# Attention: pair sums joined by accumulating DMAs, one set of sum products a block, and another order of SyncE's transfers

**Trace summary.** One profiled execution on the slowest core, in us unless ns is written; L12 is line 12 of the kernel. 1 busy time (PEld: TensorE's weight loads), 2 busy tenths in 40 slices (PEclk: granted clock), 3 DMA queues, 4 the chain that ended last, 5 costly groups with the idle time before them and its releaser, 6 DMA issues. The chain is left out here.

```text
span 3578.8 us, 54827 instructions
## 1 busy us (share of the span) xinstructions
PE 3402.0 (95%) x19242; PEld 1384.1 (39%) x19242; DVE 2510.4 (70%) x4050; ACT 2150.2 (60%) x2525; POOL 1656.2 (46%) x810
## 2 busy tenths in 40 slices
PE   6999996999999999999999999969869999799999
PEld 3444442233333333333333333324434444344444
DVE  7777774777777777777777777718754444467775
ACT  3444442577777777777777777646645555566664
POOL 0000001587887887887887887766641111100000
PEclk8999997899999999999999999989989999899999
DMA  5444544232332322322323323127854544566553
GB/s 198 162 173 165 178 149 118 67 88 67 89 83 71 91 77 76 91 71 82 91 66 87 89 64 92 47 91 281 291 193 195 199 188 176 234 245 241 233 211 117
DMA packets 218326, 494.60 MB, mean 138 GB/s; under 512 B 46306, under 2 KB 80226, under 8 KB 191338
## 3 DMA queue, kind: packets, MB, share of 16 engines
q1 hardware_dynamic: 205088, 441.92, 37.4%
q10 hardware_dynamic: 13056, 50.33, 3.5%
HBM read 255.18 MB, written 186.67 MB: 123 GB/s over the span
## 5 line engine op out<-in xcount | busy, mean ns | idle before, releaser
L896 DVE TENSOR_REDUCE p_half_max<-p_scores 128x1 f32<-128x512 f32 x2048 | 1287.1, 685 | 376.1 <-PE p_scores L1017 361.3
L862 POOL TENSOR_TENSOR p_pair_sum<-p_probT 128x1024 f32<-128x1024 f32 x512 | 1205.5, 2363 | 348.0 <-ACT p_probT L983 347.7
L983 ACT ACTIVATE p_probT<-p_scoresT 128x1024 f32<-128x1024 f32 x1024 | 1008.1, 1024 | 321.8 <-PE p_scoresT L1039 215.8
L1017 PE MATMUL p_scores<-p_kq 96*128 96x512 f16 x2048 | 700.2, 387 | 22.2 <-DMA p_kq<-p_hi_lo 22.0
L1036 PE MATMUL p_scoresT<-p_kq 106*128 106x512 f16 x2048 | 640.9, 379 | 5.4 <-ACT p_probT L983 5.3
L1045 PE MATMUL p_acc<-p_probT,p_v 128*32 128x512 f32 x4112 | 506.7, 599 | 0.0
L1017 PEld LDWEIGHTS p_scores<-p_kq 96*128 96x128 f16 x2048 | 190.4, 97 | 595.9 <-DVE p_half_max L896 342.4
L1453 PE MATMUL p_acc<-p_hi,all_win 128*128 128x512 f16 x1024 | 389.8, 381 | 12.6 <-POOL p_lo L1358 12.6
L1453 PE MATMUL p_acc<-p_lo,all_win 128*128 128x512 f16 x1024 | 389.6, 380 | 0.0
L1404 DVE TENSOR_REDUCE p_high<-p_g 128x1 f32<-128x2048 f32 x64 | 146.3, 2286 | 247.0 <-ACT p_g L1435 247.0
L1435 ACT ACTIVATE p_g<-p_acc,p_b_in,p_alpha 128x512 f32<-128x512 f32 x256 | 194.0, 778 | 173.9 <-PE p_acc L1453 173.8
(11 more groups left out here) (187 smaller groups left out, 4302.4 us busy)
## 6 DMA issues: line engine op xcount, KB each, us to landing
h_s<-p_g SPq DMA_DIRECT2D x64, 1024.0 KB, 3.9
p_h<-h_s SPq DMA_DIRECT2D x64, 1024.0 KB, 8.2
p_kq<-p_hi_lo SPq DMA_DIRECT2D x384, 128.0 KB, 2.4
p_x<-x SPq DMA_DIRECT2D x33, 1024.0 KB, 8.9
p_oT<-oT_s SPq DMA_DIRECT2D x36, 512.0 KB, 4.6
p_raw<-xnT_s SPq DMA_DIRECT2D x17, 1024.0 KB, 6.6
p_recip<-recip_s SPq DMA_DIRECT2D x65, 256.0 KB
p_ctx<-ctxT SPq DMA_DIRECT2D x16, 1024.0 KB, 6.9
```

The costliest lines, as they stand in the source:

```text
L862: pool.tensor_tensor(pair_sum[:, p, j:j + 2, :], probT[:, p % 2, j:j + 2, 0, :], probT[:, p % 2, j:j + 2, 1, :], ALU.add).then_inc(s_pre, 2)
L896: dve.tensor_reduce(half_max[:, par, j * 4 + n // 2, n % 2:n % 2 + 1], scores[:, u % 3, :], axis=AX.X, op=ALU.max, negate=True).then_inc(s ...
L983: act.activation(probT[:, p % 2, j, :, :], scoresT[:, j % 2, :, :], ACT.Exp).then_inc(s_exp, 1)
L1017: pe.matmul(scores[:, u % 3, :], kq[par][0:QK, 1, j, (blk % 2 * 4 + qt) * P:(blk % 2 * 4 + qt + 1) * P], kq[par][0:QK, 0, j, half * CH:(ha ...
```

**Starting point.**

| what | value |
|---|---|
| median of 3 runs | 3581.16 us (3581.12 to 3582.08) |
| profiled execution, its own time | 3580.61 us |
| its span | 3578.8 us |
| mean granted TensorE clock | 0.974 |
| TensorE busy | 3402.0 us (95%) |
| VectorE busy | 2510.4 us (70%) |
| ScalarE busy | 2150.2 us (60%) |
| GpSimd busy | 1656.2 us (46%) |

**Computes.**

```python
logits = jnp.einsum('bhqd,bhkd->bhqk', qh, kh) / jnp.sqrt(PROJ_DIM)
tril = jnp.tril(jnp.ones((S, S)))
logits = logits + jnp.log(tril * 1e-09 + 1e-09)
attn = jax.nn.softmax(logits, axis=-1)
out = jnp.einsum('bhqk,bhkd->bhqd', attn, vh)
```

**Patch.** GpSimd writes the pair sums of p = 0 and 2 to `pair_sum` and those of p = 1 and 3 to `quad_sum`, which now has a copy for even and for odd blocks. It then issues two DMAs of its own in each block (1 MB each) that add `pair_sum` onto `quad_sum`. TensorE multiplies the two results with ones in a single set of eight products, in the next block at p = 3. With that there is one copy of the sums by ScalarE a block, one transfer out and one back, and no addition by VectorE; the reciprocals are made and used a block later. ScalarE writes acc straight into `oT` and GpSimd normalises in place; `scaled` is gone, since ScalarE scales `raw` in place. SyncE issues the twelve transfers of a pair's split parts in groups of 4, 3, 2 and 3 between its other transfers, where all twelve went at once. The last block's sums are made without a DMA, from all four parts.

```diff
# SyncE, the loop over blocks
-                if blk % 2 == 1 and n + 2 < PAIRS:
-                    load_parts(n + 2)
-                if blk % 2 == 1 and n + 3 < PAIRS:
-                    load_raw(n + 3)
-                spread_sums(blk)
+                parts = blk % 2 == 1 and n + 2 < PAIRS
+                if blk >= 2:
+                    spread_sums(blk)
+                if parts:
+                    parts_ready(n + 2)
+                    load_parts(n + 2, 0, 4)
+                if blk >= 2:
+                    store_recips(blk)
+                if parts:
+                    load_parts(n + 2, 4, 7)
+                if blk >= 2:
+                    load_recips(blk)
+                if parts:
+                    load_parts(n + 2, 7, 9)
                 if blk % 2 == 0 and 0 < n and n + 1 < PAIRS:
                     wait_apart(sync, s_pv, blk * 4 + 2)
                     load_v(n + 1)
+                if blk + 1 < BLOCKS:
+                    store_max_rows(blk + 1, place[blk, "maxima"])
+                if parts:
+                    load_parts(n + 2, 9, 12)
+                if blk + 1 < BLOCKS:
+                    load_max_rows(blk + 1)
+                if blk % 2 == 1 and n + 3 < PAIRS:
+                    load_raw(n + 3)
                 if blk % 2 == 1 and n > 0:
                     store_oT(n - 1, blk + 2)
-                if blk + 1 < BLOCKS:
-                    load_max_rows(blk + 1, place[blk, "maxima"])
-                store_recips(blk)
-                load_recips(blk)
-                store_first_sums(blk)
 # GpSimd
+            def join_pairs(blk, o):
+
+                pool.wait_ge(s_pre, blk * 16 + (o * 8 + 16))
+                pool.dma_start(quad_sum[:, blk % 2, o], pair_sum[:, o], accum_op=ALU.add).then_inc(s_quad[o], 16)
...
             for blk in range(BLOCKS):
                 for p in range(4):
                     for j in (0, 2):
-                        if j == 0 and p % 2 == 0 and blk + p > 0:
-                            pool.wait_ge(s_sum, blk * 2 + p // 2)
+                        if j == 0 and p % 2 == 0 and blk > 0:
+                            pool.wait_ge(s_quad[p // 2], blk * 16)
+                        if j == 0 and p % 2 == 1 and blk > 1:
+                            pool.wait_ge(s_sum, blk - 1)
                         pool.wait_ge(s_exp, blk * 16 + (p * 4 + j + 4))
-                        pool.tensor_tensor(pair_sum[:, p, j:j + 2, :], probT[:, p % 2, j:j + 2, 0, :], probT[:, p % 2, j:j + 2, 1, :],
+                        out = pair_sum[:, p // 2] if p % 2 == 0 else quad_sum[:, blk % 2, p // 2]
+                        pool.tensor_tensor(out[:, j:j + 2, :], probT[:, p % 2, j:j + 2, 0, :], probT[:, p % 2, j:j + 2, 1, :],
                                            ALU.add).then_inc(s_pre, 2)
+                        if j == 0 and p == 2 and blk + 1 < BLOCKS:
+                            join_pairs(blk, 0)
+                        if j == 0 and p == 0 and blk > 0:
+                            join_pairs(blk - 1, 1)
...
-                    if p == 1:
+                    if p == 2 and blk >= 2:
                         normalise(blk)
 # TensorE
-            def sums(blk, o, done):
-
-                u = place[blk, "sums", o]
-                pe.wait_ge(s_pre, done)
+            def sums(blk, parts):
+
+                u = place[blk, "sums"]
                 bank_free(u)
-                for p in (2 - 2 * o, 3 - 2 * o):
+                for n, part in enumerate(parts):
                     for j in range(4):
-                        last = pe.matmul(scores[j * HD:(j + 1) * HD, u % 3, :], ones[:, 0:HD], pair_sum[:, p, j, :],
-                                         start=(p % 2 == 0), stop=(p % 2 == 1))
+                        last = pe.matmul(scores[j * HD:(j + 1) * HD, u % 3, :], ones[:, 0:HD], part[:, j, :],
+                                         start=(n == 0), stop=(n == len(parts) - 1))
...
-                        if p % 2 == 1 and j == 0:
-                            sums(blk, p // 2, blk * 16 + 8 * (p // 2) + 8)
+                        if p == 3 and j == 0 and blk > 0:
+                            for o in range(2):
+                                pe.wait_ge(s_quad[o], blk * 16)
+                            sums(blk, [quad_sum[:, (blk - 1) % 2, o] for o in range(2)])
```

More of the change, by code:

```diff
@@ L666, in attend @@
         kq = [m.sb(f"kq{p}", [QK_ROWS, 2, 4, S], F16) for p in range(3)]
-        raw, scaled = m.sb("raw", [P, 2, S]), m.sb("scaled", [P, 2, S])
+        raw = m.sb("raw", [P, 2, S])
         hi_lo = m.sb("hi_lo", [P, 4, S], F16)
@@ L670, in attend @@
         probT = m.sb("probT", [P, 2, 4, 2, CH])
-        pair_sum = m.sb("pair_sum", [P, 4, 4, CH])
+        pair_sum, quad_sum = m.sb("pair_sum", [P, 2, 4, CH]), m.sb("quad_sum", [P, 2, 2, 4, CH])
         oT = m.sb("oT", [P, 2, S])
-        pv_out, sum_out = ([m.sb(f"{name}{o}", [P, CH]) for o in range(2)] for name in ("pv_out", "sum_out"))
-        some_sums, all_sums = m.sb("some_sums", [P, 2, 16]), m.sb("all_sums", [P, 16])
-        some_recips, recip = m.sb("some_recips", [P, 16]), m.sb("recip", [P, CH])
+        sum_out = m.sb("sum_out", [P, CH])
+        some_sums, some_recips, recip = m.sb("some_sums", [P, 16]), m.sb("some_recips", [P, 16]), m.sb("recip", [P, CH])
         half_max, negmax = m.sb("half_max", [P, 2, 16, 2]), m.sb("negmax", [P, 16])
@@ L693, in attend @@
         s_exp = m.sem("exp")
-        s_pre = m.sem("pair_sum")
+        s_pre, s_quad = m.sem("pair_sum"), m.sems("quad_sum", 2)
         s_pv, s_sum = m.sem("pv"), m.sem("sums")
@@ L697, in attend @@
         s_raw, s_sums_out = m.sem("pv_evacuated"), m.sem("sums_evacuated")
-        s_sd, s_ss = m.sems("sums_stored", 2), m.sem("sums_spread")
-        s_added, s_rec = m.sem("sums_added"), m.sem("reciprocal")
+        s_sd, s_ss = m.sem("sums_stored"), m.sem("sums_spread")
+        s_rec = m.sem("reciprocal")
         s_rd, s_rb = m.sem("recips_stored"), m.sem("recips_in")
@@ L714, in attend @@
                     by_dve.append(by_dve[-1] + 1)
-                if p % 2 == 1 and n == 1 and blk * 4 + p < BLOCKS * 4 + 2:
-                    place[blk, "sums", p // 2] = len(by_dve)
+                if (p, n) == (3, 1) and blk > 0:
+                    place[blk, "sums"] = len(by_dve)
                     by_dve.append(by_dve[-1])
-        sums_at = {u: key[0] * 2 + key[2] + 1 for key, u in place.items() if key[1] == "sums"}
+        sums_at = {u: key[0] for key, u in place.items() if key[1] == "sums"}
         def wait_apart(eng, sem, count):
@@ L732, in load_raw, with parts_ready @@
                 if n > 0:
-                    wait_apart(sync, s_split, n * 4)
+                    wait_apart(sync, s_lo, n * 2)
                 for o, src in enumerate((kT_s, qT_s)):
                     sync.dma_start(raw[:, o:o + 1, :], src[b * P:(b + 1) * P, g:g + 1, :]).then_inc(s_in, 16)
-            def load_parts(n):
-                par = n % 3
+            def parts_ready(n):
                 wait_apart(sync, s_lo, n * 2 + 2)
@@ L741, in load_parts @@
                     wait_apart(sync, s_st, (n - 2) * 32)
[L742 to L745, removed]
+            def load_parts(n, first, end):
+                for k in range(first, end):
+                    r, j = k // 4, k % 4
+                    k_part, q_part = ((0, 2), (1, 2), (0, 3))[r]
+                    sync.dma_start(kq[n % 3][r * HD:(r + 1) * HD, :, j, :],
+                                   hi_lo[j * HD:(j + 1) * HD, k_part:q_part + 1:q_part - k_part, :]).then_inc(s_qk[n % 3], 16)
             def load_v(n):
@@ L751, in spread_sums, with store_max_rows, load_max_rows @@
             def spread_sums(blk):
[L753 to L763, removed]
+                wait_apart(sync, s_sums_out, blk - 1)
+                sync.dma_start(sums_s, sum_out[0:P:HD, :]).then_inc(s_sd, 16)
+                wait_apart(sync, s_sd, (blk - 1) * 16)
+                sync.dma_start(some_sums[:, :], sums_s.rearrange("j (a c) -> (j a) c", c=16)).then_inc(s_ss, 16)
             def store_recips(blk):
-                wait_apart(sync, s_rec, blk + 1)
-                wait_apart(sync, s_out, blk + 2)
+                wait_apart(sync, s_rec, blk - 1)
                 sync.dma_start(recip_s.rearrange("j (a c) -> (j a) c", c=16), some_recips[:, :]).then_inc(s_rd, 16)
             def load_recips(blk):
-                wait_apart(sync, s_rd, blk * 16 + 16)
+                wait_apart(sync, s_rd, (blk - 1) * 16)
+                wait_apart(sync, s_out, blk + 1)
                 sync.dma_start(recip[:, :], recip_s.unsqueeze(1).broadcast_to([4, HD, CH])).then_inc(s_rb, 16)
-            def load_max_rows(blk, u):
+            def store_max_rows(blk, u):
                 wait_apart(sync, s_red, by_dve[u])
                 sync.dma_start(rows_s.rearrange("r (a c) -> a r c", c=P), max_rows[:, :, :]).then_inc(s_md, 16)
+            def load_max_rows(blk):
                 wait_apart(sync, s_md, blk * 16 + 16)
@@ L794, in _ @@
```

(79 more changed lines are left out.)

**Forecast.** The prediction took TensorE to bound the attention stage: 3581 us less three quarters of the 123 us ceiling for the removed products (123 x 0.75) gave about 3488 us, with a range of 3458 to 3565 us in 8 of 10 cases.

**Outcome.** Slower: a run takes 3.1% more time than it did.

The kernel takes 3692.78 us (median of 4 runs, 3689.46 to 3692.98) against 3581.39 us before: ratio 1.031, 95% interval 1.0295 to 1.0326. It is 111 us slower, outside the range that was given. The profiled execution took 3692.98 us, its span is 3691.2 us, and the mean granted TensorE clock fell from 0.974 to 0.947.

A forecast was written before the change was run, and what follows sets the result against it.

The forecast's parts named there:

- TensorE is the bound and one set of products costs it 1.92 us a block: Attention stage: TensorE sets the time; removing one set in each of 64 blocks gains at most 123 us.
- A quarter of the 123 us is lost: GpSimd, at 24 or 25 of 25.3 us a block, jams TensorE through probT and exponentials, losing a quarter.
- An issue costs GpSimd 1 to 1.5 us: Guessed GpSimd time to issue one accumulating 1 MB DMA, two of them added: 1 to 1.5 us.
- The join lands within the 10.3 us that half a block leaves: The accumulating 1 MB DMA should just fit 10.3 us, as a plain transfer lands in 3.9 or 8.2 us.
- The join passes the rows' hop: At block starts: the join meets the maxima's rows' hop to the next block, perhaps a short wait, no size given.
- The strongest way to a slower kernel: Join takes a load and store in turn, 12.1 us; half blocks 14.5 us, about 3696 us; slower overall given 0.14.

The follow-up runs named there:

- the first: Changed kernel with only the join issued at p = 0 of the next block, that of p = 0 and 1 left out: 3564.48 us.
- the second: Changed kernel with only the join issued at p = 2 beside the rows' hop, that of p = 2 and 3 left out: 3599.08 us.

**Why the prediction was wrong.**

The kernel became 111 us slower (3581.4 to 3692.8 us), where 3488 us was forecast, because the accumulating DMAs (two joins a block) occupy the DMA engines and delay SyncE's small transfers, on which TensorE waits. With these DMAs left out and all else as in the changed kernel it took 3489.8 us, so they cost 203 us. The two pages, whose spans are 207.3 us apart, divide this into 124.5 us of idle time of TensorE (312.3 against 187.8 us) and 82.8 us of longer busy time (3378.9 against 3296.1 us). The idle time is the wait for the maxima's rows, 124.8 us, which is not there without the joins. Hardly any of it comes by way of GpSimd: TensorE waited 6.6 us for exponentials with the joins and 5.9 us without. (ScalarE did wait 38.5 us for pair sums from 600 to 2200 us, but little of that reached TensorE.) The busy time goes with the clock: the six-microsecond stretch in which TensorE came back from a gap of 5.6 us has a granted clock of 0.50, and over the stretch from 1400 to 1800 us it is 0.94 against 1.00 without the DMAs.

*TensorE is the bound and one set of products costs it 1.92 us a block, at most 123 us in all.* Right as a ceiling. The products with ones took 123.3 us where they had taken 248.2, and without the DMAs the kernel gained 91.6 us.

*A quarter of the 123 us is lost because GpSimd becomes nearly as busy as TensorE.* The kernel without the DMAs took 3489.8 us, which is near the 3488 us only by luck, as the cause given is not what took the quarter: GpSimd issued no DMA there and was busy 343.33 of 400 us, and TensorE was idle 2.7 of 400 us. The two pages' spans differ by 94.9 us and the products with ones by 124.9 us. Of the 30 us between, 23 stand at the products for the maxima: 12.6 us of longer busy time (712.8 against 700.2 us) and 10.5 us of idle time in front of them (32.7 against 22.2 us). From 1000 to 2200 us the weight loads of these products waited 489 times for VectorE's maxima, where they had waited 379 times before. That points to VectorE, but no run isolated it.

*An issue costs GpSimd 1 to 1.5 us.* It took 0.86 to 1.16 us in the timeline, mostly below the guess. The pair sums also ran longer, those into `quad_sum` 2549 ns in the mean where they took 2361 ns without joins. This bound nothing: from 600 to 2400 us GpSimd waited 306.5 us for exponentials.

*The join lands within the 10.3 us that half a block leaves.* Right in the median: 8.0 us, and GpSimd waited for a join 15.9 us in all from 600 to 2400 us.

*The join passes the rows' hop, which may add a short wait at block starts.* This is the step that failed. The collision was named and given no price in the sum; it cost 203 us, 124.8 us of it in waits for the rows. It was judged by whether the join itself would be in time, and not by what the join does to the transfers beside it. A split part went from 2.4 to 6.0 us, and the maxima's rows took 15 us from ready to used in the one block that was followed. SyncE issues in order, and waits for each store before its load, so lateness in one hop is handed to the next: the reciprocals' hop held back the rows' store, and the rows' load then queued behind three split parts.

*The strongest way to a slower kernel: the join takes 12.1 us, half a block becomes 14.5 us, 3696 us.* The time is 3 us off the measured one by luck, as the mechanism was not what happened. The join took 8.0 us and GpSimd's wait for it was small. The one way to a slower kernel that had a price went by the join's latency, and the loss came by another.

What made a 1 MB transfer so heavy is the add. A plain copy of the same bytes to the same place took 2.9 us of all 16 engines, against 5.2 us with the add, and the whole kernel then took 3515.9 us, in the one run that was made. The Trainium skill, Collectives: The Full Stack, "The bandwidth ceiling: the fold count and why AG ≠ RS ≠ AR", states that ReduceScatter is slower than AllGather not through the cycles of the add but because the add needs two source reads, with a measured ratio of 1.93 between the two on four ranks. As an estimate by that rule the ratio here would be near 2; the traces give 5.2 / 2.9 = 1.8, which is near it, but no run here shows the reads. The Trainium skill, DMA: Bandwidth & Descriptors, "SWDGE vs HWDGE vs iDMA", has each DMA engine take turns between the queues that GpSimd and the hardware feed. No run here shows the turns. The traces show small transfers that do get through beside a join, but late: from 1000 to 2000 us the median landing of the reciprocals' store was 1.4 us before and 7.0 us after (8 KB each):

```profile
recip_s<-p_some_recips SPq DMA_DIRECT2D x36, 8.0 KB, 1.4
```

```profile
recip_s<-p_some_recips SPq DMA_DIRECT2D x34, 8.0 KB, 7.0
```

The regrouping of the split parts had no term in the prediction. It is worth something: with all twelve at once and the joins in place the kernel took 3739.0 us in one run, 46 more. But no order that was tried removed the lateness: with the last three moved behind the rows' load the wait for the rows fell to 69.2 us, VectorE stood still for the sums' hop, and the kernel took 3765.1 us. With only one of the two joins it took 3564.5 or 3599.1 us, so the cost follows the amount of accumulating traffic in the block, and less the moment of it. In these two runs TensorE waited 12.9 and 27.5 us for the rows, and VectorE 54.5 us for the sums' hop in the first, ScalarE 105.1 us for the next q in the second (and 28.9 us for pair sums, so a small part can come by way of GpSimd there): other transfers came late too, not the rows alone. The diff also moved the reciprocals' hop ahead of the rows' hop, where the kernel before had it behind; without the joins this cost no wait for the rows, but whether the old order would have spared the rows beside the joins was not tried. Smaller joins, or joins in fewer blocks, were not tried either.

**What to carry to other kernels.**

Price a new large DMA by the engine time that it takes from the transfers beside it, not only by whether it lands in time itself: here two joins a block, landing with some 2 us to spare, cost 203 us. Before adding traffic, list the small transfers that a saturated engine waits for, with their slack, and look whether one in-order queue issues them all; there one hop hands its delay to the next. Moving work from the bounding engine to the DMA engines was worth 92 us in itself and lost more than twice that; that a plain copy in the same place cost only 26 us shows how much of it hung on the add.

**What the runs showed of the hardware.**

- An accumulating DMA of 1 MB within SBUF took 1.8 times the DMA engines' time of a plain copy (5.2 against 2.9 us of all 16), at the same number of packets, and landed in 8.0 against 5.3 us.
- The loss was much more than proportional: joins of 2.9 us of all 16 engines cost 26 us, joins of 5.2 us cost 203 us. The step from no join to the copy raised the DMA share of a 400 us stretch from 0.32 to 0.55 and cost 26 us; that from the copy to the add raised it to 0.64 and cost 177 us.
- The accumulating DMAs went with slower pair sums on GpSimd, 2500 and 2549 ns in the mean for the two destinations; with plain copies, issued as often, they took 2362 and 2357 ns, and 2363 and 2361 ns with no DMA. Why is open.
- TensorE's granted clock was 0.50 in the six microseconds in which a gap of 5.6 us ended, and back at 0.95 in the next six. With such a wait about every second block (30 waits, 123.6 us from 600 to 2400 us), the longer busy time (82.8 us) came to two thirds of the idle time (124.5 us).
